# Blank rows for the experts' padding: written ahead of the routing, or scattered behind each expert's last row after it

### Which function is being tuned?

```python
h = rmsnorm(x) * norm_w                          # x: (2048, 256), after the attention layer
scores = softmax(h @ router_w.T)                 # 32 experts
topk_w, topk_ids = top_k(scores, 4); topk_w /= topk_w.sum(-1)
ids = topk_ids.reshape(-1); sort_idx = argsort(ids); tok_idx = sort_idx // 4
xs = h[tok_idx]                                  # 8192 rows, expert by expert
gu = ragged_dot(xs, w1, group_sizes)             # 256 -> 2 * 128
g, u = split(gu, 2)
ys = ragged_dot(silu(g) * u, w2, group_sizes)    # 128 -> 256
routed = (ys back in token order, 4 per token) weighted by topk_w, summed
shared = (silu(h @ sg) * (h @ su)) @ sd
out = x + routed + shared
```

### What does the change do?

The 17 large blank writes are left out, with their waits; the blank tile behind the last region (L624) stays. Once the last block is counted, VectorE works out for each partition and expert the place `count + partition + start of the expert's region`, and GpSimd scatters one blank tile of 128 rows to each of the 32 experts, behind the last real scatters. SyncE waits for 96 scatters instead of 64.

```diff
     "xload": [(-30.4,)],
-    "blank": [(-30.4,)],
...
     "send": [(199.1, 0), (235.3, 1)],
-    "blanks": [(199.2, 0), (235.3, 1)],
...
+        gap_at = sb("gap_at", E, dt=U32)
...
-            sp.wait_ge(S["sent"], 16 * TOPK * NB)
-            sp.wait_ge(S["blank_sent"], 16 * (NB + 2))
+            sp.wait_ge(S["sent"], 16 * (TOPK * NB + E))
+            sp.wait_ge(S["blank_sent"], 16)
...
                 if name == "send":
                     b, = ix
                     pool.wait_ge(S["slot_out"], b + 1)
                     pool.wait_ge(S["hr_out"], b + 1)
-                    pool.wait_ge(S["blank_sent"], 16 * (b + 2))
...
+                if name == "lists":
+                    pool.wait_ge(S["rows_out"], 1)
+                    for e in range(E):
+                        g.indirect_dma_start(out=slotted, out_offset=bass.IndirectOffsetOnAxis(ap=gap_at[:, e:e + 1], axis=0),
+                                             in_=blank, in_offset=None).then_inc(S["sent"], 16)
...
-                if (name, *ix) in BLANKS:
-                    t = BLANKS[name, *ix]
-                    act.wait_ge(S["blank_sent"], 16 * (t + 1))
-                    act.dma_start(by_rank[t * P:(t + 1) * P, :, :],
-                                  blank.unsqueeze(1).broadcast_to([P, E, WIDE])).then_inc(S["blank_sent"], 16)
...
             def spread_tiles():
                 total = W3[:, E:2 * E]
                 me, of, ahead, row_at, w_at, t_at = (lane[:, k:k + 1] for k in range(6))
+                done(v.scalar_tensor_tensor(out=hot[:, 0, :], in0=total, scalar=me, in1=expert_at, op0=ALU.add, op1=ALU.add))
+                v.tensor_copy(gap_at, hot[:, 0, :]).then_inc(S["rows_out"], 1)
                 done(v.tensor_scalar(cnti[:, 0, :], total, float(P - 1), None, ALU.add))
...
                 if name == "rows":
-                    pe.wait_ge(S["rows_out"], 1)
+                    pe.wait_ge(S["rows_out"], 2)
```

More of the change, by code:

```diff
@@ L200 @@
     "send": [(188.9, 0), (235, 1)],
-    "blanks": [(189, 0), (235.1, 1)],
 }
@@ L275 @@
     "send": [(177.5, 0), (200.5, 1)],
-    "blanks": [(177.5, 0), (200.5, 1)],
 }
@@ L280 @@
 PER_BLOCK = ("osq", "nin", "npow", "yn", "yt", "yg", "op", "x2", "xin", "lnp", "xn", "rmp", "hh", "base", "hr", "ht", "htb", "rt", "mx", "ex",
-             "tk", "rank", "slot", "send", "blanks")
+             "tk", "rank", "slot", "send")
 FILL = ("nin", "yn", "op", "x2", "xn", "hh", "rt", "mx", "tk", "rank", "slot")
@@ L344 @@
 SCHEDULE = schedule()
-BLANKS = {item: t for t, item in enumerate([item for item in SCHEDULE if item[0] in ("blank", "blanks")][:NB + 1])}
 AFTER_SUM = {"ht": "htb_in", "rt": "rt_in", "rank": "rank_in"}
@@ L564, in gated_delta_moe @@
         O, U = (KS, QS), (UR, W[3])
-        by_rank = slotted[0:E * STRIDE, :].rearrange("(e r) w -> r e w", e=E)
         s_in, s_wq, s_w, s_pool, s_vch = (sem(n) for n in ("inputs_loaded", "projection_loaded", "weights_loaded", "pool_steps", "vector_steps"))
```

### Where does the old version spend its time?

One profiled execution on the slowest core, in us unless ns is written; L12 is line 12 of the kernel. 1 busy time (PEld: TensorE's weight loads), 2 busy tenths in 40 slices (PEclk: granted clock), 3 DMA queues, 4 the chain that ended last, 5 costly groups with the idle time before them and its releaser, 6 DMA issues.

```text
span 1139.8 us, 31658 instructions
## 1 busy us (share of the span) xinstructions
PE 968.4 (85%) x12409; PEld 828.2 (73%) x12409; DVE 674.4 (59%) x1635; ACT 489.7 (43%) x937; POOL 628.4 (55%) x784
## 2 busy tenths in 40 slices
PE   4876899988898999899888978987586779999996
PEld 2764798787788878778877867876485456888785
DVE  6368848565755757576475648647833343444447
ACT  4533445354543535454353536433242323554441
POOL 3041148856874885798488568744313112665555
PEclk8687879789877977987798889789778899999998
DMA  6737026529366952936685370011052713444466
GB/s 239 212 87 205 1 58 192 155 71 268 106 178 177 242 145 75 272 110 180 189 230 148 78 201 16 30 46 37 24 241 83 306 65 113 146 151 142 138 216 226
DMA packets 181697, 165.32 MB, mean 145 GB/s; under 512 B 75299, under 2 KB 173996, under 8 KB 180656
## 3 DMA queue, kind: packets, MB, share of 16 engines
q10 hardware_dynamic: 70624, 72.52, 22.6%
q1 hardware_dynamic: 103296, 73.91, 21.8%
q0 software_dynamic: 7632, 16.87, 4.4%
HBM read 65.76 MB, written 101.55 MB: 147 GB/s over the span
## 4 chain that ended last, share of the span: by engine, by line
PE 50%; POOL 16%; DVE 12%; issue 7%; another core or an unknown queue 2%; DMA 2%; ACT 2%; SPq 0%; DVEq 0%; POOLq 0%; ACTq 0%
PE ps L1670 7%; POOL arena L815 6%; PE ps L1580 5%; POOL arena L812 5%; PE ps L1695 4%; DVE arena L1162 4%; PE ps L1445 3%; POOL nrm L778 3%; PE ps L1597 3%; PE ps L1499 3%; PE ps L1509 3%; PE ps L1661 2%; PE ps L1478 2%; PE ps L1489 2%
## 5 line engine op out<-in xcount | busy, mean ns | idle before, releaser
L1162 DVE SCALAR_TENSOR_TENSOR arena<-ps,cw,arena 128x256 f32<-128x256 f32 x384 | 155.3, 474 | 42.1 <-ACT arena L947 42.1
L1445 PE MATMUL ps<-work,arena 128*128 128x259 f32 x512 | 156.2, 460 | 16.8 <-DVE arena L1162 10.1
L1445 PEld LDWEIGHTS ps<-work,arena 128*128 128x128 f32 x512 | 112.7, 229 | 42.8 <-DVE arena L1162 11.6
L867 POOL DMA_INDIRECT picked<-work x95 | 93.8, 988 | 82.9 <-issue 51.6
L856 POOL DMA_INDIRECT slotted<-hr,slots x64 | 63.5, 993 | 103.2 <-DVE slots L1313 87.0
L815 POOL TENSOR_TENSOR arena<-arena 128x31 f32<-128x31 f32 (+15 forms) x186 | 109.1, 587 | 14.6
L1351 DVE TENSOR_TENSOR work<-work,ps 128x128 f32<-128x128 f32 (+1 forms) x111 | 34.1, 307 | 127.5 <-ACT work L1058 111.1
L812 POOL TENSOR_TENSOR arena<-arena 128x31 f32<-128x31 f32 (+15 forms) x186 | 96.2, 517 | 12.4
L1670 PE MATMUL ps<-arena,work 128*128 x380 | 98.0, 380 | 1.3 <-ACT work L1052 0.8
L837 POOL TENSOR_TENSOR work<-work,ec 128x512 f32<-128x512 f32 x32 | 33.6, 1049 | 103.9 <-PE ps L1538 86.4
L947 ACT ACTIVATE arena<-ps,cw 128x256 f32<-128x256 f32 x128 | 57.4, 470 | 75.7 <-PE ps L1445 59.1
(11 more groups left out here) (234 smaller groups left out, 2255.8 us busy)
## 6 DMA issues: line engine op xcount, KB each, us to landing
slotted<-blank ACTq DMA_DIRECT2D x17, 4128.0 KB, 19.2
arena<-in_w SPq DMA_DIRECT2D x2, 6528.0 KB, 27.4
arena<-tab SPq DMA_DIRECT2D x96, 128.0 KB, 3.8
work<-slotted SPq DMA_DIRECT2D x95, 129.0 KB
arena<-picked SPq DMA_DIRECT2D x8, 1024.0 KB, 13.7
work<-tab SPq DMA_DIRECT2D x32, 128.0 KB, 3.5
arena<-in_w_qkv SPq DMA_DIRECT2D x1, 2048.0 KB, 7.5
xin<-in_x SPq DMA_DIRECT2D x16, 128.0 KB, 5.2
```

The source lines that it names most:

```text
L867: g.indirect_dma_start(out=picked, out_offset=bass.IndirectOffsetOnAxis(ap=to, axis=0), in_=yrow(j), in_offset=None, bounds_check=TOPK * T ...
L1162: v.scalar_tensor_tensor(out=acc_, in0=bank_of("proj", p, s_, i)[:, k:k + W2], scalar=cw[:, u, k:k + 1], in1=acc_, op0=ALU.mult, op1=ALU.a ...
L1445: ins = mm(to[:, 0:WX], wqkv[:, k, m:m + P], xt2[:, p % 3, k, :], start=k == 0, stop=k == KD - 1)
```

### What were the times without the change?

| | before |
|---|---|
| median of 3 runs | 1140.73 us |
| the profiled execution's time | 1141.5 us |
| its span in the profile | 1139.8 us |
| busy, TensorE matmul / VectorE / ScalarE / GpSimd | 85% / 59% / 43% / 55% |
| DMA issues of blank rows | 17 of 4128 KB, 19.2 us to landing |
| GpSimd scatters of rows (L856) | 64, 63.5 us busy |
| HBM read / written | 65.76 MB / 101.55 MB |
| mean granted TensorE clock | 0.862 |

### What happened to the run time?

Run time went up by 3.0%.

| | before | after |
|---|---|---|
| median of the runs | 1140.19 us (10 runs, 1132.15 to 1150.35) | 1174.37 us (10 runs, 1166.73 to 1180.01) |
| ratio to before, 95% interval | | 1.0303 (1.026 to 1.0346): slower |
| the profiled execution's time / span | 1141.5 / 1139.8 us | 1179.3 / 1177.5 us |
| DMA issues of blank rows | 17 of 4128 KB | 32 scatters of 129 KB |
| HBM written | 101.55 MB | 33.92 MB |

What follows compares the result with a forecast made beforehand. The expert tiles' row loads were taken to wait for 32 GpSimd scatters behind the last routing: 1140.7 us, plus about 40.6 for rows' delay and slow start, minus 3 gained, gives 1178 us, range 1169 to 1188.

Steps and rivals of the forecast that it cites:

- The scatters run at 1.27 us each: Behind the last block's routing on GpSimd: 32 blank scatters start from 945.4 to 984.7 us, the last issued at 985.7.
- a bound of 5: End of the routing: before the change, a scatter lands within 5 us of its issue; 2 us were taken.
- All 95 tiles move: Expert tiles: TensorE transposes the first tile's rows before the last shared block, so it waits and all tiles behind move.
- the four shared blocks: TensorE work in the scatters' stretch: only four shared blocks' worth, said to be done by 953 us already.
- 2.9 us are lost to a slow start after the wait: TensorE after the wait for rows: eight matmuls took 6.34 us after another wait, four 1.72 at 953; 2.9 us lost.
- the rows' delay: SyncE before the first expert tile: the list is read at about 987.7 us, 37.7 us later than before.
- 3 us are gained from the missing blank writes: Opening of the kernel: some waits may go without the blank writes; 3 us allowed as gain.
- The way to the other side: Recurrence: blank writes hold up loads and ScalarE, removal gives back about 38 us, for 1140 us; chance of within 1% 0.03.

### Why was the prediction right?

**The main cause.** The changed kernel is slower because 32 scatters, one behind the other on GpSimd, stand between the last block's routing and the first expert tile. They took 40.3 us (945.20 to 985.45), and TensorE's wait for the first rows became 38.7 us, where it had been 1.2. The same scatters added to the kernel before, its blank writes kept, gave 1179.4 us; 16 of them gave 1153.4; all 32 with the writes taken out, as in the change, 1174.4; none 1140.

The forecast was 1178 us, 1169 to 1188, and the result 1174.4. Its steps:

- *The scatters run at 1.27 us each, the last is issued at 985.7 us and the list of tiles read at 987.7.* Measured: every 1.267 us, the last one over at 985.45, the list read at 987.38. Pace and start of four real scatters in the trace of before were enough to place the end of 32 new ones to 0.3 us. From the end of the last scatter to the reading of the list 2 us were taken, inside a bound of 5; it was 1.9. From the start of its instruction the last scatter took 2.31 us to land. By the Trainium skill, "DMA: Bandwidth & Descriptors", "Anatomy of one DMA", a DMA issued from GpSimd takes about 2.0 us and its bytes over 436 GB/s: an estimate of 2.3 us for these 129 KB; the trace agrees, while the last scatter of the kernel that kept its blank writes took 2.67.
- *All 95 tiles move, since TensorE turns tile 0 ahead of the last shared block.* The first rows came 37.2 us later (952.99 to 990.17), and the last shared block waited with them. Of the four shared blocks that were said to be done by 953 us, three were; the fourth is this last one.
- *2.9 us are lost to a slow start after the wait.* This is the term that was mis-sized. The granted clock was 0.58 in the wait (950 to 986 us) and 0.74 from 986 to 1000 us (1 is 2.4 GHz; the low level is 1.2), and the shared block's first product took 2.92 us instead of 1.72. The first tile's product starts 38.8 us later than before (956.49 to 995.25), of which 37.2 is the rows' delay: 1.6 us. The term was priced at eight matmuls from another wait, where here the first four of the shared block took 2.92 us and the four behind them their usual 0.87.
- *3 us are gained from the missing blank writes.* This term had no row behind it, and the profiles have 0.2 us of it (real scatters at 940.05 against 940.27). The medians differ by 34.2 us and the two profiled executions by 37.8, so a few microseconds may be there: with the writes put back the median was 1179.4 instead of 1174.4, but the intervals of the ratios, 1.0302 to 1.0382 and 1.026 to 1.0346, overlap, and no run leaves the writes out without adding the scatters. It stays open. In the recurrence the DMA share fell from 0.64 to 0.17 with no gain in pace.
- *The way to the other side, blank writes that secretly hold the recurrence up*, did not come: 1373 matmuls in the window of 100 us from 360, 1389 before.

The sum said 37.6 us more, and the spans of the two profiles differ by 37.7: 37.2 for the rows, 1.6 for the slow start, less 1.1, since the stretch from the first tile's product to the last took 157.6 us against 158.7. That it comes out so close is in part luck: the losses were put 1.8 us too high (the slow start 1.3, the rows' delay 0.5), and so was the gain by about as much, 3 us where the profile has 1.1, and that at another place. The path and its main term, the scatters' 40 us, were right for the reason given.

The sum has no entry for what the same scatters do to the other engines, and needed none, as nearly all of them were waiting anyway. It would have been wrong for the neighbouring kernel: with the row loads waiting for their own experts' scatters alone I expected 1147 to 1153 us and measured 1169.3. There the tiles could start, but with the scatters 1.27 us apart TensorE's finished work was seen by ScalarE and VectorE 4 to 8 us late, and one tile was multiplied in 35 us; with the scatters 2.4 us apart it was 14. Spacing them is no remedy by itself: that kernel took 1191.1 us, as GpSimd was busy with them until 1012.7 us. Both the wait and the close issue would have to go before the 40 us could be hidden; no run shows a kernel that does it.

### What carries over to other kernels?

Large transfers that run ahead, beside work they don't slow, can be cheaper than small ones at the right place: 17 blank writes of 4128 KB cost nothing that could be measured here, 32 scatters that move 4128 KB in all behind the last decision cost 34 us. Before something is moved to a point where a stage ends, count the instructions that one engine must issue there and multiply by its measured spacing; halving the rows in each did not help, halving their number did. And relaxing a wait is worth only what the engines behind it can do meanwhile: look whether their signals still come on time.

### What did the runs show of the hardware that was not expected?

TensorE's finished work is seen late by the other engines while GpSimd issues indirect DMAs close behind each other. It is there in the changed kernel (timeline, 947 to 962 us; L1675 is a transpose whose result ScalarE takes in L1055, L1686 a product whose result VectorE takes in L1351):

```profile
950.35 0.38 PE L1675 MATMUL ps<-ident,work 128*128 128x128 f32 x2
950.57 1.03 PE L1686 MATMUL ps<-arena,work 128*128 128x256 f32 x4
...
954.35 0.39 ACT L1055 ACTIVATE work<-ps 128x256 f32<-128x256 f32 x1 [2.45 <-remote]
...
958.62 0.42 DVE L1351 TENSOR_TENSOR work<-ps,work 128x256 f32<-128x256 f32 x1 [6.26 <-remote]
```

The results of 950.73 and 951.60 us are taken at 954.35 and 958.62: 3.6 and 7.0 us late, 8 and 11 blank scatters into the row, which follows four real ones at the same pace. The same stands already in the kernel before, beside the four real scatters of seven of the 16 blocks; here one of them (timeline, 853 to 864 us; L1528 is the product whose result ScalarE takes in L1006):

```profile
854.58 1.07 POOL L856 DMA_INDIRECT slotted<-hr,slots  x1 [1.06 <-DVE slots L1313]
855.04 1.15 PE L1528 MATMUL ps<-work 64*64 64x64 f32 x32 [0.24 <-DVE work L1235]
...
858.48 0.96 POOL L856 DMA_INDIRECT slotted<-hr,slots  x1 [0.30 <-issue]
...
860.43 0.60 ACT L1006 ACTIVATE work<-ps 128x512 f32<-128x512 f32 x1 [3.91 <-remote]
```

TensorE is done at 856.19 and ScalarE goes on at 860.43. At one scatter every 2.40 us, and at one send of a tile's results every 1.63 us in the tiles' steady run, nothing of it is seen; at 1.27 to 1.29 us it is. Half the bytes do not take it away: with scatters of 64 rows instead of 128, 1.21 us apart, results were taken 2.4 and 6.5 us late. The other direction was not late where it could be read: in the kernel whose row loads wait for their own scatters, TensorE went on 0.14 us after the end of ScalarE's copy, in the middle of the row. What carries the delay no run shows. The Trainium skill, "SBUF — State Buffer", "SBUF: two separate sides", tells of a VectorE operation that keeps GpSimd from writing its descriptors; what is seen here goes the other way, from GpSimd's DMAs to TensorE's results, and the scatters keep their 1.27 us.

The same may be behind differences between executions that look like noise. The stretch of the 95 tiles took 162.3 us in the profile of the kernel with both blank writes and scatters, 158.7 in the kernel before and 157.6 in the changed one, and the sends that came 1.30 us or less behind the one before them were 24, 11 and 5. Whether the close sends lengthen the stretch or follow from it is not shown.
